# The drive added by TensorE as three bf16 pieces, and p kept in units of q's weight

**Profiler page.** How to read it: one execution, slowest core, us unless ns; L and a number is a source line. 1 busy time by engine, 2 the same in 40 slices (tenths; PEclk the granted TensorE clock), 3 DMA queues, 4 the chain that set the end, 5 groups by cost and what they waited for, 6 DMA issues and landing times.

```text
span 728.1 us, 32965 instructions
## 1 busy us (share of the span) xinstructions
PE 662.3 (91%) x12101; PEld 598.1 (82%) x12101; DVE 675.7 (93%) x4624; ACT 431.8 (59%) x2310; POOL 175.2 (24%) x372
## 2 busy tenths in 40 slices
PE   2537999999999999999999999999999999999998
PEld 1326888988889898888888888898888888888888
DVE  5899999999999999999999999999999999999972
ACT  3866656566564655656565665656656565655643
POOL 0001231313222131322223222221322222132234
PEclk9999999999999999999999999999999999999999
DMA  8600000000000000000000000000000000000000
GB/s 313 205 2 2 3 3 11 4 9 4 10 3 3 10 3 10 4 10 4 3 11 3 10 3 11 2 4 10 3 10 4 11 3 3 10 4 10 4 9 9
DMA packets 8626, 13.60 MB, mean 19 GB/s; under 512 B 1520, under 2 KB 7984, under 8 KB 8208
## 3 DMA queue, kind: packets, MB, share of 16 engines
q1 hardware_dynamic: 8464, 11.50, 4.6%
HBM read 9.40 MB, written 2.10 MB: 16 GB/s over the span
## 4 chain that ended last, share of the span: by engine, by line
PE 44%; DVE 43%; ACT 5%; issue 4%; DMA 2%; SPq 0%; POOL 0%; DVEq 0%; POOLq 0%
PE down_ps L520 17%; PE up_ps L506 8%; PE coup_ps L455 7%; PE coup_ps L448 7%; DVE hidden L776 6%; DVE th_lo L684 4%; DVE force L706 4%; DVE p_part L622 4%; DVE cubic L687 3%; DVE p_sum L642 3%; DVE q_raw L718 3%; PE warm_ps L536 2%; DMA wf<-in_w_up 2%; DVE base L663 2%; DVE w L617 2%
## 5 line engine op out<-in xcount | busy, mean ns | idle before, releaser
L506 PE MATMUL up_ps<-q_hi,w 128*128 128x128 f16 x2176 | 224.7, 219 | 0.6 <-POOL q_lo L807 0.6
L448 PE MATMUL coup_ps<-th_hi,c 128*128 128x16 f16 x4096 | 182.3, 171 | 26.7 <-ACT th_hi L347 23.3
L506 PE MATMUL up_ps<-q_lo,w 128*128 128x128 f16 x1088 | 195.5, 219 | 0.0
L448 PEld LDWEIGHTS coup_ps<-th_hi,c 128*128 128x128 f16 x4096 | 148.7, 97 | 55.8 <-ACT th_hi L347 44.6
L837 POOL TENSOR_TENSOR hidden<-hidden,comb_s 128x128 f32<-128x128 f32 x272 | 123.8, 457 | 290.9 <-DVE force L706 243.8
L347 ACT ACTIVATE th_hi<-q 128x32 f16<-128x32 f32 x384 | 88.0, 229 | 174.7 <-DVE q L718 172.9
L506 PEld LDWEIGHTS up_ps<-q_hi,w 128*128 128x128 f16 x2176 | 173.8, 97 | 0.8 <-POOL q_lo L807 0.7
L455 PE MATMUL coup_ps<-th_lo,c 128*128 128x16 f16 x2048 | 131.8, 173 | 29.6 <-DVE th_lo L684 24.4
L520 PE MATMUL down_ps<-hidden,wd 128*128 128x128 f32 x1088 | 157.8, 285 | 0.0
L455 PEld LDWEIGHTS coup_ps<-th_lo,c 128*128 128x128 f16 x2048 | 85.9, 97 | 62.6 <-DVE th_lo L684 42.0
L520 PEld LDWEIGHTS down_ps<-hidden,wd 128*128 128x128 f32 x1088 | 133.3, 191 | 0.0
(11 more groups left out here) (87 smaller groups left out, 919.5 us busy)
## 6 DMA issues: line engine op xcount, KB each, us to landing
wf<-in_w_up SPq DMA_DIRECT2D x1, 4224.0 KB, 13.3
wd<-in_w_down SPq DMA_DIRECT2D x1, 2048.0 KB, 22.4
out<-out_s SPq DMA_DIRECT2D x16, 128.0 KB, 2.1
xs<-in_x SPq DMA_DIRECT2D x1, 1920.0 KB, 18.4
sel<-in_spread SPq DMA_DIRECT2D x1, 408.0 KB, 18.1
cf<-in_coupling SPq DMA_DIRECT2D x1, 256.0 KB, 2.6
xs<-in_x SPq DMA_DIRECT2D x1, 128.0 KB, 2.3
ident<-in_identity SPq DMA_DIRECT2D x1, 64.0 KB, 2.3
```

Of the source, the lines that this page charges most:

```text
L448: nc.tensor.matmul(coup_ps[:, m * B:(m + 1) * B], c16[:, part, k, m * P:(m + 1) * P], th_hi[:, k, :], start=part == m == k == 0, stop=Fals ...
L506: last = nc.tensor.matmul(up_ps[j % 4][:, h * TOK:(h + 1) * TOK], w16[:, part, k, h, j * P:(j + 1) * P], q[:, k, :], start=n == 0, stop=n ...
```

**Timings so far.**

- time, median of 3 runs: 729.99 us (729.94 to 730.53)
- profiled execution: 729.92 us, span 728.1 us
- first and last force: start 9.8 and 701.2 us
- PE, PEld, DVE busy: 91%, 82%, 93%
- ACT, POOL busy: 59%, 24%
- chain that ended last: PE 44%, DVE 43%, ACT 5%, issue 4%
- costliest line of the chain: down_ps L520, 17%
- granted TensorE clock: full

**Task.**

```python
DT, EPSILON, ALPHA, BETA, CLAMP = 0.01, 0.08, 0.7, 0.8, 20.0
# cond 16x256, x 16x128x256 (batch, time, features), coupling 256x256, bias 256

def derivative(q, p, drive):
    dq = q - q ** 3 / 3.0 - p + drive + tanh(q) @ coupling.T + bias
    dp = EPSILON * (q + ALPHA - BETA * p)
    return dq, dp

def rk4_step(q, p, drive):
    dq1, dp1 = derivative(q, p, drive)
    dq2, dp2 = derivative(q + 0.5 * DT * dq1, p + 0.5 * DT * dp1, drive)
    dq3, dp3 = derivative(q + 0.5 * DT * dq2, p + 0.5 * DT * dp2, drive)
    dq4, dp4 = derivative(q + DT * dq3, p + DT * dp3, drive)
    q = clip(q + DT / 6.0 * (dq1 + 2 * dq2 + 2 * dq3 + dq4), -CLAMP, CLAMP)
    p = clip(p + DT / 6.0 * (dp1 + 2 * dp2 + 2 * dp3 + dp4), -CLAMP, CLAMP)
    return q, p

q, p = cond, cond
for t in range(128):
    q, p = rk4_step(q, p, x[:, t])
    trace[:, t] = q

h = trace.reshape(-1, 256)                          # 2048 tokens
combine = top-2 of softmax(h @ W_router.T), of 8 experts
shared = (silu(h @ Wg) * (h @ Wu)) @ Wd * sigmoid(h @ W_sgate.T)      # width 704
sparse = sum_e combine[:, e] * (silu(h @ Wg_e) * (h @ Wu_e)) @ Wd_e   # width 176 each
out = x + (shared + sparse).reshape(16, 128, 256)
```

**Patch.** The three scaled copies of the drive, made by ScalarE, go. ScalarE only adds bias and shift to x; VectorE splits the result into three bf16 pieces, twice two operations per block. At the start of every stage TensorE adds the three pieces, 32 columns each, into the coupling's bank through an identity scaled like the coupling; these matmuls wait for the q before. p is kept divided by Q_NEXT[0], so that p_part, base and the rest of k = 0 fall away; p and the rests now take 12 VectorE instructions a step. The FFN of a block now spans 43 stages of the lists, finishing at 43 and 45, and so reaches into the block after the next; its hidden instructions are moved off the stages with k = 0, some routing operations come behind force, and WARM counts from 11 instead of 13. GpSimd waits for a stage's summands only in stages that have work for it. Left out below are declarations and the renumbered stages of ScalarE's and GpSimd's routing work.

```diff
@@ -66,22 +66,38 @@
 assert np.float32(R3_Q1) == 1.0
 SQUARE = [math.sqrt(c / 3.0) for c in C]
 LINEAR = [C[0] + 1.0, C[1], C[2], C[3] + W1]
-P_LOW, P_HIGH = C[0] * (-CLAMP - SHIFT), C[0] * (CLAMP - SHIFT)
-UP_AT = [st for st in range(3, 25) if st % 4 != 2]
-SILU_AT = [s + 1 for s in UP_AT]
-HIDE_AT = [s + 2 for s in UP_AT]
-SPREAD_AT = [12, 15, 18, 22, 26]
+def err(z):
+    return float(np.float32(z)) - z
+R4_SUM = float(np.float32(R4_Q1)) * (1.0 + float(np.float32(R4_Q2 / R4_Q1)) + float(np.float32(R4_Q3 / R4_Q1)))
+LINEAR[3] -= (R4_SUM - (R4_Q1 + R4_Q2 + R4_Q3) + R4_Q2 * err(LINEAR[0]) + R4_Q3 * (err(R2_Q1) + err(LINEAR[1]))
+              + LINEAR[3] * (err(LINEAR[2]) + err(R3_Q2)))
+P_LOW, P_HIGH = [C[0] * (c - SHIFT) / Q_NEXT[0] for c in (-CLAMP, CLAMP)]
+P_IN_V1 = -P_IN_Q[0] * Q_NEXT[0] / R2_Q1
+P_IN_Y3 = -P_IN_Q[1] * Q_NEXT[0]
+P_IN_Y4 = -P_IN_Q[2] * Q_NEXT[0] / R4_Q1
+HIDE_AT = [5, 6, 10, 14, 15, 17, 18, 19, 21, 22, 23, 25, 26, 27, 29, 30, 31]
+SILU_AT = [s - 1 for s in HIDE_AT]
+UP_AT = [s - 2 for s in HIDE_AT]
+TURN_AT = 13
+SPREAD_AT = [15, 19, 23, 27, 31]
 COPY_AT = [SPREAD_AT[j // GROUP] + 1 + (j % GROUP) // 2 for j in range(TILES)]
-WEIGH_AT = list(range(13, 30))
-DOWN_AT = [14, 18, 18, 22, 22, 25, 26, 26, 27, 27, 28, 28, 29, 29, 30, 30, 31]
+WEIGH_AT = [16, 17, 18, 20, 21, 22, 24, 25, 26, 28, 29, 30, 34, 37, 38, 40, 41]
+POOL_AT = {0, 1, 3, 10, 11, 12, *WEIGH_AT}
+DOWN_AT = [18, 18, 22, 22, 26, 26, 30, 30, 31, 33, 33, 34, 37, 39, 39, 41, 42]
+FINISH_AT = [STAGES + 11, STAGES + 13]
 assert len(UP_AT) == len(DOWN_AT) == len(WEIGH_AT) == TILES and len(SPREAD_AT) == GROUPS
 assert all(w >= max(s, c) and d > w for w, s, c, d in zip(WEIGH_AT, HIDE_AT, COPY_AT, DOWN_AT))
-WARM = [6, 10, 11] + [max(0, 13 - 12 * UP_AT.count(st) - 8 * DOWN_AT.count(st) - 4 * SPREAD_AT.count(st))
-                      for st in range(3, STAGES)]
-DRIVES = (C[0], C[2], C[3])
+assert DOWN_AT[-1] < FINISH_AT[0] and FINISH_AT[-1] < STAGES + DOWN_AT[0]
+WARM = [max(0, 11 - 12 * UP_AT.count(st) - 8 * (DOWN_AT + [0]).count(st) - 8 * DOWN_AT.count(st + STAGES)
+            - 4 * SPREAD_AT.count(st)) for st in range(STAGES)]
 W_PARTS = 8
 W_COLS = KC * 2 * F // W_PARTS
 SUM_AT = 4
...
+HALF = STEPS // 2
+X_FIRST = [12, 13]
+X_AT = [1, 3]
+SPLIT_FIRST = [2, 5]
+SPLIT_AT = [16, 20, 24, 28]
 ROUTE_OPS = 7
-ROUTE_AT = {1: (0, 1), 2: (2,), 4: (3,), 5: (4,), 6: (5,), 7: (6,)}
-FINISH_AT = [2, 3]
+ROUTE_AT = {1: (0,), 2: (1,), 3: (2,), 7: (4,)}
+ROUTE_LATE = {6: (3,), 8: (5,), 10: (6,)}
...
@@ -251,7 +266,15 @@
         def blocks(block_of):
             for b in range(BLOCKS):
-                block_of(b, b - 1 if b else None)
+                block_of(b)
+        def ffn_stages(b, st):
+            return [(f, at) for f, at in ((b - 2, st + STAGES), (b - 1, st)) if 0 <= f < BLOCKS]
+        def tail_stages():
+            return [x for st in range(FINISH_AT[-1] + 1) for x in ffn_stages(BLOCKS, st)]
         @block.sync
@@ -285,6 +308,14 @@
         w_flat = wf[:].rearrange("p k h f -> p (k h f)")
         hidden_flat = hidden[:].rearrange("p j t -> p (j t)")
+        def upper(x, steps):
+            return x[:, steps].rearrange("p t m b -> p (t m b)").bitcast(BF16)[:, 1::2]
+        def flat(x, steps):
+            return x[:, steps].rearrange("p t m b -> p (t m b)")
         def w_tile(j):
...
+            def bias_x(b, m):
                 act.wait_ge(in_x, 32 if b else 16)
-                nc.scalar.activation(drive[:, bass.ts(b, STEPS), d, m, :], xs[:, bass.ts(b, STEPS), m, :],
-                                     ACT.Identity, bias=bias_c[:, d, m:m + 1], scale=DRIVES[d]).then_inc(driven, 1)
-            for x in range(3 * KC):
-                drive_part(0, x)
+                nc.scalar.activation(xb[:, bass.ts(b, STEPS), m, :], xs[:, bass.ts(b, STEPS), m, :],
...
@@ -439,15 +467,25 @@
             def couple(b, st):
-                pe.wait_ge(hi_ready, b * STAGES + st + 1)
-                if isinstance(b, int) and b == 0 and st == 0:
-                    pe.wait_ge(setup_v, 9)
+                n = b * STAGES + st
+                if n == 0:
+                    pe.wait_ge(setup_v, 10)
+                else:
+                    pe.wait_ge(q_ready, n)
+                if st % (4 * HALF) == 0:
+                    pe.wait_ge(x_split, 4 * b + 2 + 2 * (st // (4 * HALF)))
+                t = b * STEPS + st // 4
+                at = slice(t, t + 1)
+                for x, piece in enumerate((upper(xb, at), upper(x_rest, at), flat(x_low, at))):
+                    nc.tensor.matmul(coup_ps[:, 0:CB], ident_u[:], piece, start=x == 0, stop=False,
+                                     skip_group_check=True)
+                pe.wait_ge(hi_ready, n + 1)
                 for part in range(2):
                     for m in range(KC):
                         for k in range(KC):
                             nc.tensor.matmul(coup_ps[:, m * B:(m + 1) * B], c16[:, part, k, m * P:(m + 1) * P],
-                                             th_hi[:, k, :], start=part == m == k == 0, stop=False,
-                                             skip_group_check=True)
+                                             th_hi[:, k, :], start=False, stop=False, skip_group_check=True)
...
@@ -523,22 +561,23 @@
                                                     skip_group_check=True)
                         last.then_inc(down_ready, 1)
-            def one_block(b, f):
+            def one_block(b):
                 for st in range(STAGES):
                     couple(b, st)
                     prepare(b * STAGES + st)
-                    if f is not None:
-                        if isinstance(f, int) and st == 0:
-                            pe.wait_ge(in_wd, 2 * 16)
-                            pe.wait_ge(in_const, 4 * 16)
-                        ffn(f, st)
+                    if b == 1 and st == 0:
+                        pe.wait_ge(in_wd, 2 * 16)
+                        pe.wait_ge(in_const, 4 * 16)
+                    for f, at in ffn_stages(b, st)[::-1]:
+                        ffn(f, at)
+                    if b:
                         for _ in range(WARM[st]):
                             nc.tensor.matmul(warm_ps[:, 0:P], c16[:, 0, 0, 0:P], c16[:, 0, 0, 0:P],
                                              start=True, stop=True)
             blocks(one_block)
-            for st in range(STAGES):
-                ffn(BLOCKS - 1, st)
+            for f, at in tail_stages():
+                ffn(f, at)
         @block.vector
...
+            step(nc.vector.tensor_scalar(ident_u[:], ident[:], scale[:, 0:1], None, ALU.mult))
...
             assert done[0] == SETUP_V
+            def split_x(b, part):
+                first = b * STEPS + part // 2 * HALF
+                steps = slice(first, first + HALF)
+                if part % 2 == 0:
+                    dve.wait_ge(x_biased, KC * (b + 1))
+                    op = nc.vector.tensor_tensor(flat(x_rest, steps), flat(xb, steps), upper(xb, steps), ALU.subtract)
+                else:
+                    dve.wait_ge(x_split, 4 * b + part)
+                    op = nc.vector.tensor_tensor(flat(x_low, steps), flat(x_rest, steps), upper(x_rest, steps),
+                                                 ALU.subtract)
+                op.then_inc(x_split, 1)
+            split_x(0, 0)
+            split_x(0, 1)
             def prepare(n):
...
@@ -611,74 +665,50 @@
                         if x:
                             dve.wait_ge(w_scaled, x + 2)
                         power(x, 1).then_inc(w_scaled, 1)
+                b, st = n // STAGES, n % STAGES
+                if b == 0 and st in SPLIT_FIRST:
+                    split_x(0, 2 + SPLIT_FIRST.index(st))
+                if b + 1 < BLOCKS and st in SPLIT_AT:
+                    split_x(b + 1, SPLIT_AT.index(st))
                 if LO_AT <= n < LO_AT + TILES:
                     w, w_hi, w_lo = w_tile(n - LO_AT)
                     dve.wait_ge(w_hi_ready, n - LO_AT + 1)
                     nc.vector.scalar_tensor_tensor(w_lo, w, scale[:, 1:2], w_hi, ALU.mult, ALU.subtract
                                                    ).then_inc(w_lo_ready, 1)
-            def parts_of_p(x):
-                nc.vector.tensor_tensor(p_part[:, x:x + 2], p_factor[:, x:x + 2], p_now[:].rearrange(
-                    "p m b -> p (m b)").unsqueeze(1).to_broadcast([P, 2, CB]), ALU.mult).then_inc(p_parted, 1)
-            parts_of_p(0)
-            parts_of_p(2)
-            def scan_stage(b, st, slot):
+            def scan_stage(b, st, slot, late):
                 i, k = st // 4, st % 4
                 n = b * STAGES + st
                 t = b * STEPS + i
                 q = q_in[k][:] if k else q0_of(i)
-                def update_p():
-                    if k:
-                        part = p_sum[:]
-                    else:
-                        dve.wait_ge(p_parted, 2 * (t + 1))
```

(172 more changed lines are left out.)

31 lines of the change are left out of this document (10 added, 21 removed).

**Predicted.** Bound: a serial chain of 512 coupling stages, 1.24 us each undisturbed, at most 3.5 us per block to win. Net 1.5 us x 15 blocks = 22, block 0 about 3 more, tail plus 2 to 3: 730 - 23 = 707 us, range 698 to 719.

**After the run.** New time over old: 0.9642, so faster.

The changed kernel takes 704.09 us (703.95 to 704.15, 4 runs) against 730.18 us of the kernel before (4 runs; the 729.99 us above are the median of 3 of them): ratio 0.9642, 95% interval 0.9625 to 0.9659.

The account below looks back on a forecast made before the run.

Parts of the forecast that it names:

- The sign: Whole kernel: the change makes it faster, chance 0.90, against 0.03 within 0.2% and 0.07 slower.
- the first stage of each step: Stage with k = 0: much of the excess sits there, the next q starting 1.52 us after q_raw instead of 1.24.
- block 0: First block, taken as bound by DVE: the change gives about 3 us more there.
- the link: At k = 0: p_part, rest and base stand ahead of th_lo, and PE sits idle 0.16 us until it comes.
- The size of that gain: Stages with k = 0: 0.28 us saved in each of 8 per block, 2.2 us per block.
- The placing: Routing work, all blocks: moving and thinning it gives some 0.4 us more per block.
- The drive's matmuls: Three more per stage, about 0.11 us: hidden in light stages, adding 0.1 to 0.15 us in ten, 1.1 us per block.
- The rival: PE the true limit in most stages: drive matmuls fully exposed, 53 us cost, kernel near 747 us; chance of slower 0.07.
- 36 us of savings: Whole kernel, in the case with PE as limit: some 36 us saved, set against 53 us of exposed drive matmuls.
- The tail: End of kernel: gains eight downs of the block before, 3.9 us partly hidden in waits, so plus 2 to 3 us.

**Why the prediction was right, and in which steps it was not.**

The kernel was forecast at 707 us, 698 to 719, and took 704.09, 26.1 us less than before. The sign held, and most of the gain came where it was forecast, in the first stage of each step. That the sum came within 3 us is in part luck: blocks 2 to 15 gave 2.05 us each instead of 1.5, 28.6 us in all, and that made up for block 1, which gave 0.1, and block 0, which gave 0.8 of 3 us.

**The cause.** The main cause of the gain is VectorE's queue around the end of a step. Before, a product of p (p_part, 128x64) and a subtraction (rest) stood between the q that ends a step and its clip, the instruction that bounds it and that square, cubic and force need. In the second half of a block the clip started 0.60 us after that q, after the change 0.29 us, and through square, cubic and force the next q came 1.52 us after it before and 1.27 us after. The change with the old placing of the FFN kept 16.2 of the 26.1 us (714.91 us); the new placing made the other 9.9. With four instructions of the old size put back on VectorE the kernel took 718.63 us, 13.5 us more.

**The product was long because of GpSimd.** In these stages, four in a block, GpSimd multiplied hidden at the same time and the product took 0.41 us. In the stages with k = 0 of the first half, without that multiplication beside it, it took 0.22 us, the clip started at 0.40 us and stages 8 and 12 took 1.33 and 1.32 us. So about 0.8 of the 1.4 us that a block gained in its stages with k = 0 came of the longer product, an estimate: four stages at 1.52 less 1.32 us. Taking the product out was enough for it: with the old placing, where GpSimd still multiplies there, three of the four stages took 1.28 us. At 0.41 us the product outlasts VectorE's wait for the old q by itself: the subtraction behind it started 0.50 us after that q. The forecast had the 0.41 us and what stood beside it, but gave it to all eight steps. It also has the change put no hidden instruction into such a stage; of VectorE's there was none before either.

**Which instructions wait on the path.** It was forecast that the product of p, the rest and the base (another 128x96 subtraction) delay th_lo, the small half of tanh(q), and that TensorE's wait for it makes the next q late. The stage was right, the link was not. TensorE did wait, but its last work was not what q waited for: where TensorE comes last, as in the late stages of the changed kernel, q starts 0.28 us after the first th_lo matmul; before, it started 0.42 us after it, and 0.23 us after force. With only a 128x32 and a 128x96 instruction put back at k = 0, the kernel took 705.75 us, 2.1 us more: they lie in time that VectorE spends waiting anyway. Two of 128x64 besides, one ahead of the old q and one behind it, brought the other 11.4 us. The one ahead does not show: the stage that it stands in takes 1.29 us with it and 1.28 without. With the one behind, the clip starts 0.12 us later, and force with it. At 0.22 us it does so only together with the subtraction that follows it; a product of 0.22 us alone there was not run.

**The size of that gain.** Forecast: 0.28 us in each of eight stages, 2.2 us a block, from one step's timeline. Over blocks 3 to 14 the stages with k = 0 took 1.44 us before and 1.26 after, 1.4 us a block. The one read was one of the four with the long product.

**The placing.** Moving the routing was put at 0.4 us a block. The new lists gave 1.0 us a block (41.63 to 40.63 us). The stages out of which or into which routing operations were moved and that changed by it (1, 5, 7 and 10) gave 0.4 of it together, as forecast, although two of 0.28 us each now stand between force and q in stage 10, which takes 1.51 us. The other 0.6 us, net, come of the placing of the downs and spreads, which the forecast put at nothing: stages 19 and 23, which came behind four spreads and two downs at once, fell from 1.52 to 1.33 us.

**The drive's matmuls.** Put at 0.11 us in ten stages of 32, 1.1 us a block. Placement right, size too large: three follow each other in 0.07 to 0.08 us, and the six stages behind two downs and four behind ups with a spread are the ones that grow. Leaving out two of three saved 0.31 us a block, and issuing all three once more cost 0.83, so the three cost some 0.5 us, an estimate from these two. The rival, TensorE as the limit in every stage and 53 us of cost, falls: doubling them cost 11.2 us. Its 36 us of savings are also smaller than the forecast's own terms, which add up to 39 to 40 us (2.6 us in 15 blocks, 3 in block 0, less the tail) and would have put it near 743 us.

**The ends.** Block 0 was to give 3 us; it gave 0.8. Its stages with a weight product of 0.74 us on VectorE stayed at 1.59 us for k = 1 to 3, and only the one at k = 0 went from 1.87 to 1.79. The tail was to cost 2 to 3 us and cost 3.1.

**Missed altogether.** Block 1 took 44.2 us, 0.1 less than before, since TensorE ran at 1.2 GHz for most of its first half; the weight loads of a tile's ups took 1.15 us there instead of 0.64. Before, only the first tile's were slow, with 1.03 us. With the warm matmuls of block 1 filled up, they took 0.64 us from the second tile on, and block 1 took 42.0 us.

The Trainium skill, "TensorE: Matmul & The Clock Gate", section "Wait — 56ns, not 53.3ns?", puts back-to-back matmuls of 128 columns at about 56 ns warm and 107 ns cold, with a floor of about 25 ns for short ones. By that the traces agree: the ups' matmuls start 55 to 56 ns apart in the later blocks and 107 ns apart in the slow part of block 1, the drive's 25 to 29 ns apart.

**What to carry to other kernels.**

In an in-order queue, look at what stands between the value that the loop waits for and the first consumer on the loop's path. Here 128x32 and 128x96 instructions put there cost 2.1 us, since they fitted for the most part into a wait that the engine had anyway, and one of 128x64 more, with which they no longer fitted, brought most of another 11.4. Compare the same instruction in several stages: one that takes 0.41 us beside another engine's work and 0.22 us without it tells more than its mean. A chain of 87% on one engine does not make that engine the limit; here it took doubling and removing some of its work to tell. When work is spread over two blocks of a pipeline, look at the block in which the second half does not exist yet: filler that was reduced for it is missing there.

**What the runs showed of the hardware that was not expected.**

- The profile's granted clock can read full where TensorE is slow. With one drive matmul a stage instead of three it shows full clock throughout, yet in block 1 the ups' weight loads of a tile took 1.15 us, as in the changed kernel at 0.50. This is TensorE's costliest group in that kernel from 77 to 81 us; the window spans the change to 219 ns:

```profile
L544 PE MATMUL up_ps<-q_hi,w 128*128 128x128 f16 x16 | 2.3, 264 | 0.0
```

- A VectorE product with two inputs took 0.41 us beside GpSimd's multiplication of hidden and 0.22 us without it, 128x64 in both. The Trainium skill, "SBUF — State Buffer", section "SBUF: two separate sides", says that the two engines share a port pair by an exclusive lock, which a VectorE operation with two SBUF inputs needs when the GpSimd one reads SBUF; by that rule the trace agrees for the multiplication of hidden, since the longer product ends 0.08 us behind it. It does not agree for all of GpSimd's operations: the power of the routing, which reads two SBUF tiles of 128x8 and takes 1.64 us, ran over the product of the same step, and the product took 0.22 us all the same; the measurement decides. No run changed GpSimd's work alone; what the longer product cost is read from stages with and without it, 0.20 us in each of four stages a block.
